# Ternary weights through 8-bit integers, more buffers around gelu, and 32x32 transposes in LN2 and the row sums

**Profile.** The page is one execution under the profiler, slowest core; times in us unless marked ns, Lnnn a source line. Parts: engine busy times, 40 slices in busy tenths (PEclk is TensorE's granted clock), DMA queues, the critical chain, the costliest instruction groups (busy, mean ns, idle before and its releaser), DMA issues.

```text
span 1940.1 us, 23670 instructions; the slowest of 8 cores (1933.5 to 1940.1 us)
## 1 busy us (share of the span) xinstructions
PE 1864.7 (96%) x8666; PEld 859.7 (44%) x8666; DVE 1111.6 (57%) x1697; ACT 512.6 (26%) x718; POOL 34.0 (2%) x67
## 2 busy tenths in 40 slices
PE   7299899999999999999999999999999999999999
PEld 3143344444444444444444444444444444444444
DVE  5888876577776776267713774157722776147421
ACT  0377753133232320033201331023200331023200
POOL 0000000000000000000000000000000000000000
PEclk9589999999999999999999999999999999999999
DMA  9944575400542008200321004100141003100010
GB/s 297 335 152 152 173 235 145 141 1 0 116 156 77 1 2 246 78 23 1 48 84 44 1 1 109 44 22 1 22 109 44 1 1 66 44 22 1 1 44 22
DMA packets 93826, 148.43 MB, mean 77 GB/s; under 512 B 63120, under 2 KB 63248, under 8 KB 91792
## 3 DMA queue, kind: packets, MB, share of 16 engines
q1 hardware_dynamic: 84640, 113.89, 20.2%
q0 software_dynamic: 9072, 33.03, 4.9%
HBM read 115.44 MB, written 16.78 MB: 68 GB/s over the span
## 4 chain that ended last, share of the span: by engine, by line
PE 85%; DVE 5%; DMA 4%; issue 3%; ACT 2%; DVEq 1%; SPq 1%; ACTq 0%
PE FB L541 40%; PE PB L619 40%; DMA XR<-wp 2%; PE FB L465 2%; DMA WF<-wf 2%; PE PB L588 2%; DVE S L925 1%; ACT QF L300 1%; DVE QP L721 1%; DVE G L927 1%; PE FB L449 1%; ACT GT L390 1%; DVE S L924 0%; PE FB L439 0%; ACT QP L308 0%
## 5 line engine op out<-in xcount | busy, mean ns | idle before, releaser
L541 PE MATMUL FB<-LT,QF 128*128 128x512 f16 x4096 | 889.8, 380 | 8.7 <-DVE QF L715 5.8
L619 PE MATMUL PB<-QP,G 128*128 128x512 fp8e4 x3584 | 776.1, 379 | 0.0
L541 PEld LDWEIGHTS FB<-LT,QF 128*128 128x128 fp8e4 x4096 | 401.1, 98 | 495.9 <-issue 16.5
L619 PEld LDWEIGHTS PB<-QP,G 128*128 128x128 f16 x3584 | 350.8, 98 | 421.3 <-issue 0.6
L390 ACT ACTIVATE GT<-FB 128x512 f32<-128x512 f32 x256 | 152.3, 595 | 939.3 <-PE FB L541 503.2
L913 DVE TENSOR_SCALAR G<-GT,lnw_c 128x512 f16<-128x512 f32 x256 | 124.4, 486 | 209.4 <-ACT GT L390 209.4
L775 DVE SCALAR_TENSOR_TENSOR XE<-PB,small,XE 128x1024 f32<-128x1024 f32 x28 | 35.9, 1284 | 347.6 <-PE PB L619 346.0
L924 DVE TENSOR_TENSOR S<-S,GT 128x512 f32<-128x512 f32 x248 | 171.4, 691 | 50.6 <-ACT GSQ L395 50.5
L927 DVE SCALAR_TENSOR_TENSOR G<-GT,lnw_c,G 128x512 f16<-128x512 f32 x256 | 190.9, 746 | 0.0
L395 ACT ACTIVATE GSQ<-GT 128x512 f32<-128x512 f32 x256 | 161.7, 631 | 50.9 <-DVE S L925 27.6
L925 DVE TENSOR_TENSOR S<-S,GSQ 128x512 f32<-128x512 f32 x248 | 169.7, 684 | 0.0
(11 more groups left out here) (138 smaller groups left out, 668.4 us busy)
## 6 DMA issues: line engine op xcount, KB each, us to landing
XR<-wp SPq DMA_DIRECT2D x64, 512.0 KB, 5.0
XR<-x SPq DMA_DIRECT2D x48, 512.0 KB, 4.7
XE<-x POOLq DMA_DIRECT2D x32, 512.0 KB, 3.8
out<-XE POOLq DMA_DIRECT2D x31, 512.0 KB, 2.9
WF<-wf SPq DMA_DIRECT2D x15, 1024.0 KB, 33.1
XS<-x SPq DMA_DIRECT2D x12, 512.0 KB, 11.1
WV<-wv SPq DMA_DIRECT2D x4, 1024.0 KB, 12.5
WO<-wo SPq DMA_DIRECT2D x4, 1024.0 KB, 12.1
```

What stands on the lines that cost most here:

```text
L541: last = tensor.matmul(out=F[j % 4], lhsT=QF[:, j, 128 * d:128 * d + 128], rhs=LT[:, s, d, :], start=(d == 0 and s == 0), stop=(d == 7 and ...
L619: last = tensor.matmul(out=P[tg % 2][:, 512 * hh:512 * hh + 512], lhsT=G[:, j, s, 128 * tg:128 * tg + 128], rhs=QP[:, j, 512 * hh:512 * hh ...
```

**Starting point.**

- median of 3 runs: 1941.4 us (1940.43 to 1942.77)
- profiled execution: its own time: 1941.68 us
- profiled execution: span of the slowest core: 1940.1 us
- busy share: TensorE, VectorE, ScalarE: 96%, 57%, 26%
- chain that ended last: TensorE, VectorE, DMA, ScalarE: 85%, 5%, 4%, 2%
- mean granted TensorE clock, cores: 0.982 to 0.986

**Task.**

```python
x = x + attn(layernorm(x), w_qkv, w_o)      # one head; softmax over the head axis, so every weight is 1
x = x + ffn(layernorm(x))

def absmean(W):                              # ternary weights
    gamma = mean(abs(W)) + 1e-6
    Ws = W / gamma
    return sign(Ws) * minimum(round(abs(Ws)), 1.0)

def ffn(x):                                  # W_fc is 4096 x 1024, W_proj is 1024 x 4096
    h = gelu(x @ absmean(W_fc).T)
    h = layernorm(h) * ln_w + ln_b           # over the 4096 hidden units
    return h @ absmean(W_proj).T
```

**Change tried.**

- Ternary weights: before, ScalarE took sign(w + t) and VectorE min(w > t, that), with t half the scale. After, VectorE multiplies by the inverse scale into an 8-bit integer, which rounds, and ScalarE takes the sign of that integer in place. VectorE comes first, two tiles further ahead, and the ring of `W_proj` tiles is released by VectorE's operation.
- Gelu's tiles: in batch 0, `GT` has three buffers and `GSQ` two, which lie in the PSUM half `P[1]`; later `GT` has two and `GSQ` one, as before. The scans of `W_proj` have a fixed place each and write in place.
- Row sums: VectorE transposes `S1` and `S2` in 32x32 blocks and reduces them; TensorE adds what is left with four small matmuls per batch in place of eight.
- LN2's output (batches 1 to 7): VectorE transposes the f32 tile in 32x32 blocks into `TR`, SyncE moves the blocks across partitions with 16 DMAs for each group, and only then ScalarE and VectorE make the two f16 parts, straight into `LT`. Before, the two f16 parts were made first and each was transposed by one DMA.

```diff
+SCAN_AT = (1, 3, 5, 7, 9, 11, 12, 13, 15, 17, 19, 20, 21, 23, 25, 27)
+J_GP = 28
+J_QP = 30
...
+        TR = [at(f"TR{k}", [128, D], F32, hi32 + 24576 + 4096 * k) for k in range(2)]
...
+        GTQ = new("GTQ", [128, 3, 512], F32, 6144)
+        GT = lambda c: GTQ[:, c % 3 if c < NJ else c % 2, :]
...
+        GSQ = lambda c: P[1][:, 512 * (c % 2):512 * (c % 2) + 512] if c < NJ else GTQ[:, 2, :]
...
-            def transposes(gr):
-                sync.wait_ge(v_lo, gr + 1)
-                for s in range(2):
-                    sync.dma_start_transpose(out=LT[:, s, :, 128 * (gr % 4):128 * (gr % 4) + 128],
-                                             in_=HL(gr)[:, s, :]).then_inc(d_tr[gr % 2], 16)
+            def move(gr):
+
+                sync.wait_ge(v_t, gr - 3)
+                for m in range(4):
+                    for q in range(4):
+                        sync.dma_start(out=XR[at_ring[("ln2", gr)] % 4][32 * m:32 * m + 32, 256 * q:256 * q + 256],
+                                       in_=TR[gr % 2][32 * q:32 * q + 32, 256 * m:256 * m + 256]
+                                       ).then_inc(d_mv[gr % 2], 16)
...
             def sign_f(j, n=1):
-                scalar.activation(out=QF[:, j:j + n, :], in_=WF[:, j:j + n, :], func=AF.Sign, saturate=False,
-                                  bias=tf).then_inc(a_sf, n)
+                scalar.wait_ge(v_rf, j + n - 1)
+                scalar.activation(out=QF[:, j:j + n, :], in_=QF[:, j:j + n, :].bitcast(I8), func=AF.Sign,
+                                  saturate=False).then_inc(a_sf, n)
...
-                    scalar.activation(out=HL(gr)[:, 0, :], in_=XR[r % 4][:], func=AF.Copy).then_inc(a_hi, 1)
+                    sm, v = moved(gr)
+                    scalar.wait_ge(sm, v)
+                    if g == 0:
+                        scalar.wait_ge(p_fc, 32 * b)
+                    scalar.activation(out=lt(0, gr), in_=by_d(XR[at_ring[("ln2", gr)] % 4]),
+                                      func=AF.Copy).then_inc(a_hi, 1)
...
-                for q in range(4):
-                    for k, S in enumerate((S1, S2)):
-                        last = tensor.matmul(out=F[2][:, 2 * q + k:2 * q + k + 1],
-                                             lhsT=S[:, 128 * q:128 * q + 128], rhs=one,
-                                             start=True, stop=True, skip_group_check=True)
+                for a in range(4):
+                    last = tensor.matmul(out=F[2][32 * a:32 * a + 32, 0:8], lhsT=E32, rhs=rows[:, :, :, a],
+                                         start=True, stop=True, skip_group_check=True, tile_position=(0, 32 * a))
...
+                    elif g % 2 == 1:
+                        vector.drain()
+                        for k in (gr - 1, gr):
+                            if k >= 6:
+                                sm, v = moved(k - 2)
+                                vector.wait_ge(sm, v)
+                            vector.transpose(out=TR[k % 2][:].rearrange("p (m c r) -> p c m r", m=4, c=8),
+                                             in_=XR[at_ring[("ln2", k)] % 4][:]).then_inc(v_t, 1)
...
-            def quant_f(j, n=1):
-                vector.wait_ge(a_sf, j + n - 1)
-                vector.scalar_tensor_tensor(out=QF[:, j:j + n, :], in0=WF[:, j:j + n, :], scalar=tf,
-                                            in1=QF[:, j:j + n, :], op0=OP.is_gt, op1=OP.min,
-                                            saturate=False).then_inc(v_qf, n)
+            def round_f(j, n=1):
+                vector.tensor_scalar(out=QF[:, j:j + n, :].bitcast(I8), in0=WF[:, j:j + n, :], scalar1=tf, scalar2=None,
+                                     op0=OP.mult).then_inc(v_rf, n)
...
-                    if b == 0 and j % 2 == 0 and j + LA < NJ:
-                        quant_f(j + LA, 2)
+                    if b == 0 and j % 2 == 0 and j + LA + 2 < NJ:
+                        round_f(j + LA + 2, 2)
...
+                vector.drain()
+                vector.transpose(out=GTQ[:, 0, :], in_=S1[:])
+                vector.transpose(out=GTQ[:, 1, :], in_=S2[:])
+                vector.drain()
+                vector.reduce_sum(out=pscan, in_=GTQ[:, 0:2, :].rearrange("p k (n i) -> p (k n) i", i=32),
+                                  axis=AX).then_inc(v_rs, 1)
```

More of the change, by code:

```diff
@@ L8 @@
 I32 = mybir.dt.int32
+I8 = mybir.dt.int8
 BF16 = mybir.dt.bfloat16
@@ L87, in build_nc @@
         XE = [at(f"XE{k}", [128, D], F32, hi32 + 16384 + 4096 * k) for k in range(2)]
-        HLm = [at(f"HL{k}", [128, 2, D], F16, hi32 + 24576 + 4096 * k) for k in range(2)]
+        TR = [at(f"TR{k}", [128, D], F32, hi32 + 24576 + 4096 * k) for k in range(2)]
         wv_at = top[0]
@@ L105, in build_nc @@
         gt_at = top[0]
-        GT = [new(f"GT{k}", [128, 512], F32, 2048) for k in range(2)]
-        i16_at = top[0]
-        GSQ = new("GSQ", [128, 512], F32, 2048)
+        GTQ = new("GTQ", [128, 3, 512], F32, 6144)
+        GT = lambda c: GTQ[:, c % 3 if c < NJ else c % 2, :]
+        i16_at = gt_at + 4096
         split = at("split", [128, 32], F32, i16_at + 512)
@@ L111, in build_nc @@
         HL0 = [at("HLa", [128, 2, D], F16, gt_at), at("HLb", [128, 2, D], F16, s_at)]
-        HL = lambda gr: (HL0 if gr < 4 else HLm)[gr % 2]
+        HL = lambda gr: HL0[gr % 2]
         ATT = [ATT0, ATT1]
@@ L118, in build_nc @@
         ident = new("ident_c", [128, 128], F32, 512)
-        small = new("small", [128, 156], F32, 624)
+        small = new("small", [128, 188], F32, 752)
         _c = [0]
@@ L125, in cols @@
             return small[:, a:a + n]
-        one = cols(1); selu = cols(1); selv = cols(1)
+        E32 = cols(32); one = cols(1); selu = cols(1); selv = cols(1)
         mx = cols(1); icc = cols(1); cc = cols(1)
@@ L149, in build_nc @@
         d_wl = sem("d_wl")
-        d_tr = [sem(f"d_tr{k}") for k in range(2)]
+        d_mv = [sem(f"d_mv{k}") for k in range(2)]
         d_xe = [sem(f"d_xe{k}") for k in range(2)]
@@ L154, in build_nc @@
         v_rc1 = sem("v_rc1"); v_v = sem("v_v"); v_a = sem("v_a"); v_wa = sem("v_wa"); v_att = sem("v_att")
[L155 to L158, removed]
+        v_rc2 = sem("v_rc2"); v_l = sem("v_l"); v_t = sem("v_t"); v_lo = sem("v_lo")
+        v_gf = sem("v_gf"); v_tf = sem("v_tf"); v_r0 = sem("v_r0"); v_rf = sem("v_rf")
+        v_gp = sem("v_gp"); v_rp = sem("v_rp")
+        v_hi = sem("v_hi"); v_rs = sem("v_rs"); v_s2 = sem("v_s2"); v_g = sem("v_g"); v_ev = sem("v_ev"); v_i16 = sem("v_i16")
         v_uv = sem("v_uv"); v_uvs = sem("v_uvs")
@@ L179, in build_nc, with moved, by_d, lt @@
         at_ring = {what: 68 + m for m, what in enumerate(ring)}
+        def moved(gr):
+            return d_mv[gr % 2], 256 * (gr // 2 - 1)
+        def by_d(row):
+            return row.rearrange("p (q c r) -> p c q r", q=4, c=8)
+        def lt(s, gr):
+            g = gr % 4
+            return LT[:, s, :, 128 * g:128 * g + 128].rearrange("p c (q r) -> p c q r", q=4)
         def landed(r):
@@ L240, in _ @@
                 else:
-                    sync.wait_ge(v_qp, u - 3)
+                    sync.wait_ge(v_rp, u - 3)
                 r = 36 + u
@@ L246, in load @@
                 if m < 4:
-                    sync.wait_ge(v_qp, 29 + m)
+                    sync.wait_ge(v_rp, 29 + m)
                 else:
@@ L266, in _ @@
                 for gr in range(4 * b, 4 * b + 4):
-                    if gr == 4 * b:
-                        sync.wait_ge(p_fc, 32 * b)
-                    transposes(gr)
+                    move(gr)
                 while m < len(ring) and ring[m][0] != "ln2":
@@ L281, in _ @@
         def _(gpsimd):
-            gpsimd.wait_ge(v_qf, 31)
+            gpsimd.wait_ge(v_rf, 31)
             for gr in range(2):
@@ L299, in sign_f @@
             def sign_f(j, n=1):
-                scalar.activation(out=QF[:, j:j + n, :], in_=WF[:, j:j + n, :], func=AF.Sign, saturate=False,
-                                  bias=tf).then_inc(a_sf, n)
+                scalar.wait_ge(v_rf, j + n - 1)
+                scalar.activation(out=QF[:, j:j + n, :], in_=QF[:, j:j + n, :].bitcast(I8), func=AF.Sign,
+                                  saturate=False).then_inc(a_sf, n)
             def sign_p(u):
[L304 to L309, removed]
+                scalar.wait_ge(v_rp, u + 1)
+                scalar.activation(out=QP[:, u, :], in_=QP[:, u, :].bitcast(I8), func=AF.Sign,
+                                  saturate=False).then_inc(a_sp, 1)
             def ln2(b):
@@ L373, in _ @@
             scalar.preload_act_table(AF.Gelu)
-            scalar.wait_ge(v_tf, 1)
             for h in range(2):
-                scalar.activation(out=QF[:, 0, 512 * h:512 * h + 512], in_=WF[:, 0, 512 * h:512 * h + 512],
-                                  func=AF.Sign, saturate=False, bias=tf).then_inc(a_s0, 1)
-            scalar.wait_ge(a_s0, 2)
+                c = slice(512 * h, 512 * h + 512)
+                scalar.wait_ge(v_r0, h + 1)
```

(150 more changed lines are left out.)

**Outcome.** Slower: a run takes 7.3% more time than it did.

| | before | after |
|---|---|---|
| median | 1941.0 us | 2083.4 us (2082.5 to 2084.4, 4 runs) |
| ratio to before | | 1.0732, 95% interval 1.0714 to 1.0751 |
| span of the slowest core | 1940.1 us | 2082.9 us |
| busy share: TensorE, VectorE, ScalarE | 96%, 57%, 26% | 90%, 54%, 24% |
| chain that ended last | TensorE 85%, VectorE 5%, DMA 4% | TensorE 45%, VectorE 16%, SyncE's queue 13%, ScalarE 9% |

The changed kernel is slower by 142 us. Some executions of these kernels showed a lower granted clock on one die or both and took longer; the times given here are of the others. TensorE's matmuls are hardly longer in sum (1867.7 us busy against 1864.7 us); it waits. The first view is the waits of TensorE in the changed kernel: who waited for whom, us in total, times, longest.

What follows compares the result with a forecast made beforehand. The prediction took TensorE to bound the kernel, so time moves only where TensorE waits or its own work changes. Its terms: 1941.4 - 12 - 7 + 2 + 4 = 1928 us, range 1911 to 1960.

Steps and rivals of the forecast that it cites:

- batch 0's first product: Batch 0's first product, where TensorE idles 8.7 us: a shorter VectorE operation and more buffers save 12 of 13.4 us.
- the row sums: Row sums on TensorE, 1.68 us a batch: 0.8 expected with half the matmuls, about 7 us less over eight batches.
- LN2 would be longer by its copies: LN2 ends some 15 us later in a batch; 2 us added for batch 0, 4 us for batches 1 and 2.
- the price of an issue: SyncE's 64 issues a batch in LN2: estimated 0.3 us each, against 0.42 us for a small issue at the start.
- slower case: Issues keep 0.42 us, LN2 ends 22 us later, updates reach TensorE late, 44 us: 1966 us; chance of slower 0.27.
- the guess on rows: In LN2's copies: a quarter of the partitions may make an issue cheaper, 0.3 us instead of 0.42 us.

**Why the prediction was wrong.**

The main cause of the outcome: during the second product (proj) of each of batches 0 to 6, the output of LN2, the normalisation for the next batch, is moved across partitions by 64 copies that SyncE issues one after another, 0.59 us for an issue and 0.66 us from one to the next, 42 us in all. VectorE waits for them, and the update that frees TensorE's accumulator stands behind them in VectorE's order. TensorE so waits 28.9 us in batch 0, 23.4 us in batch 1, 30.8 us in batch 2 and 17 to 18 us in each of batches 3 to 6. With LN2 put back alone the kernel took 1916.7 us against 2083.4 us.

The prediction was 1928 us with a range of 1911 to 1960 us, and the time is 2083.4 us. Point by point:

- That batch 0's first product would gain 12 us from the shorter operation on VectorE and from more buffers: right. It gained 13.0 us (123.9 to 110.9 us); what each of the two gave by itself was not measured. The multiplication took 1280 ns for two tiles where 1.5 us was estimated.
- That the row sums would gain 7 us: right in mechanism, small in size. They went from 1.68 to 0.25 us a batch, 11.4 us in all.
- That LN2 would be longer by its copies and reach TensorE through the update behind it in batch 0 and through the attention work in batches 1 and 2, for 2 and 4 us: the mechanism was named rightly, the sizes were far off. The wait in batch 0 grew from 3.6 to 28.9 us, and batches 1 and 2, where nothing of the kind waited before, waited 54 us together. With the update put ahead of LN2's last step, and all the copies kept, batches 3 to 6 lost their waits and the kernel took 1991.7 us.
- The step that failed is the price of an issue. The prediction took 0.3 us for each of the 64, on the guess that a copy of 32 rows is cheaper than the 0.42 us seen for a small transfer of 128 rows, and its slower case took 0.42 us; both are too low, and the guess on rows is wrong. Four copies of 128 rows in place of 16 of 32 rows, which leave out the move across partitions, took 601 ns each, against 591 ns, and the kernel took 1917.5 us. At 0.66 us LN2 ended 38 us later in a batch (67.7 us behind the first product's end in batch 4, 29.6 us in batch 1 of the kernel before), not 15 or 22 us. The trace of the kernel before held a dearer price too: right behind the small transfers the same queue issued twelve loads, 0.61 us for each.

```profile
2.44 7.35 SPq L201 DMA_DIRECT2D XS<-x  x12
```

- What follows from that size was lost with it. The third group of proj can start some 56 us after proj begins, and in the kernel before the update was done at 35.7 us. At 15 us more it arrives in time in batches 3 to 6, and the sum had no term for them; at 38 us more it is 17 to 18 us late in each, 70 us in all. A cost that lies under a slack of some 20 us is free up to it and is paid in full, batch after batch, above it: the price of one issue was the figure to bound, since 448 of them hang on it. The prediction's slower case, 44 us for issues of 0.42 us, shows no working, does not use this slack, and gives 1966 us, which lies outside the stated range.
- No term was given to TensorE's clock behind a wait. In batch 4 the granted clock was 0.60 in the wait of 18.3 us and 0.58 for 6.8 us behind it, and proj's matmuls took 15.6 us more in sum over the kernel.

On the price of an issue: the Trainium skill's page "DMA: Bandwidth & Descriptors", section "Anatomy of one DMA", gives the sequencer about 50 ns of a transfer's fixed cost and most of the rest to the completion; it describes GpSimd's path. On the queues of SyncE and ScalarE, which this case uses, the traces show another share: an issue holds its queue for 0.59 to 0.61 us, and landing, 1.8 us, overlaps with the next issues. On the transposes: the Trainium skill's page "VectorE: DVE Perf Modes", section "The three transpose paths", says that VectorE transposes blocks of 32x32 only, not a whole 128x128 tile. No time measured here shows that rule by itself; what the traces show is the price of the rest. The 28 transposes of 1.24 us make 34 us of VectorE's time over the kernel, and it is the 448 copies behind them, which put the blocks where they belong, that cost the time. The DMA transposes that they replaced were eight issues a batch at a median of 1.30 us.

**What to carry to other kernels.**

Count the DMA issues that a change adds and price them at the dearest that issues of the same queue take in a trace, not by their bytes or rows; a few cheap ones (here 0.42 us) are no bound. Where they come one after another, fewer and larger copies (tried here only without the move across partitions), or a second issuing engine, are what shortens them. Then follow the in-order queue that waits for them: a longer side task is free until the next work behind it in that queue is late, so compare its new length with the slack at that point, at the dear end of the price as well as at the likely one. Judge the parts of a mixed change apart; here three parts gained 24 us together and the fourth cost 167 us.

**What the runs showed of the hardware.**

- An issue of a copy between two SBUF tiles takes 0.59 us for 32 rows of 1 KB and 0.60 us for 128 rows of 1 KB on SyncE's queue, 0.61 us for 32 rows on ScalarE's; the two queues issued at the same time at nearly the price of one alone (2 x 32 copies in 21.9 us). The small loads from HBM at the kernel's start took 0.38 to 0.43 us, and the twelve larger ones behind them 0.61 us each, so the price isn't the same for every kind of copy.
- VectorE turns 128x2048 f32 into 8-bit integers in 1280 ns with one multiplication, against 2346 ns for the two-input comparison into 8-bit floats.
